# Fixed buffers for the products, rounded passes in an MLP layer, and a moved ScalarE spread in a recommendation tower

### Which function is being tuned?

```python
e = jnp.stack([tbl_0[ids[:, 0]], ..., tbl_31[ids[:, 31]]], axis=1)
...
    for i in range(n_layers):                      # two layers
        z = jnp.einsum('bhd,bmd->bhmd', h, x0).reshape(batch, H * M, dim)
        out = jnp.einsum('bcd,oc->bod', z, Ws[i]) + bs[i][None, :, None]
        out = jax.nn.relu(out)
        if i != n_layers - 1:
            h = out[:, :size // 2, :]
            finals.append(out[:, size // 2:, :])
        else:
            finals.append(out)
    return jnp.sum(jnp.concatenate(finals, axis=1), axis=-1)
...
h = jnp.concatenate([z, dense_ctx], axis=1)        # 192 + 16
h = jnp.maximum(h @ W_top1 + b_top1, 0.0)          # 208 -> 512
h = jnp.maximum(h @ W_top2 + b_top2, 0.0)          # 512 -> 256
y = h @ W_top3                                     # 256 -> 1
```

### What was edited?

Three things change. Every unit gets a fixed buffer out of seven (`HOMES`) in place of the two rings, and its product waits for the unit that lived there before; GpSimd takes the low part of ("a", 0) ahead of that of ("b", 2), and TensorE uses them in that order. In ScalarE's step the spread of h_a moves from behind the rounding of ("l0", 1) to between the roundings of ("l0", 0) and ("l0", 1). The MLP's second layer is computed with three float32r passes per tile instead of float32; for that ScalarE rounds its weights and input, and VectorE makes their low parts.

```diff
-L1_USES = [("b", 0), ("b", 1), ("b", 3), ("b", 2), ("a", 0), ("a", 1), ("a", 2), ("a", 3)]
+L1_USES = [("b", 0), ("b", 1), ("b", 3), ("a", 0), ("b", 2), ("a", 1), ("a", 2), ("a", 3)]
...
-RING_WHOLE = 4
-RING_CUT = 3
+HOMES = {("l0", 0): 0, ("b", 1): 0, ("l0", 1): 1, ("a", 0): 1, ("b", 0): 2, ("b", 3): 2,
+         ("b", 2): 3, ("a", 1): 4, ("a", 2): 5, ("a", 3): 6}
+FREE_AT_ONCE, FIRST_HOMES = 3, [3, 4, 5]
...
-        whole = [sb(f"whole{r}", [128, PAIR, COLS]) for r in range(RING_WHOLE)]
-        cut = [sb(f"cut{r}", [128, PAIR, COLS]) for r in range(RING_CUT)]
+        products = [sb(f"products{r}", [128, PAIR, COLS]) for r in range(max(HOMES.values()) + 1)]
...
                     cols = slice(m * 128, (m + 1) * 128)
-                    yield (top2[:, m, h], [(wt2_sb[:, k, cols], top1[:, k, h]) for k in range(T1 // 128)],
-                           ACT.Relu, bt2_sb[:, m:m + 1], 128)
+                    operands = [(w[:, k, cols], top1_high[k][:, h]) for k in range(T1 // 128) for w in (wt2_high, wt2_low)]
+                    operands += [(wt2_high[:, k, cols], top1_low[k][:, h]) for k in range(T1 // 128)]
+                    yield (top2[:, m, h], operands, ACT.Relu, bt2_sb[:, m:m + 1], 128)
...
                 low_part(c, ("b", 1))
+                low_part(c, ("a", 0))
                 low_part(c, ("b", 2))
-                low_part(c, ("a", 0))
...
-                if SPLIT.get(unit) == PAIR:
-                    _, last = place(cut_units, RING_CUT, c, unit)
-                    if last and last[1] in DVE_LOWS:
-                        dve.wait_ge(dve_low_made, count(dve_lows, c, last[1], last[0]))
-                    elif last:
-                        dve.wait_ge(pool_low_made, count(pool_lows, c, last[1], last[0]))
+                last = lived_there(c, unit)
+                if last is None:
+                    if HOMES[unit] >= FREE_AT_ONCE:
+                        dve.wait_ge(first_used, len(FIRST))
+                elif last[1] == ("a", 0):
+                    dve.wait_ge(pool_low_made, count(pool_lows, c, last[1], last[0]))
+                    dve.wait_ge(a0_whole_used, number(c) - last[0])
+                elif SPLIT.get(last[1]) != PAIR:
+                    dve.wait_ge(unit_used, count(order, c, last[1], last[0]))
+                elif last[1] in DVE_LOWS:
+                    dve.wait_ge(dve_low_made, count(dve_lows, c, last[1], last[0]))
                 else:
-                    _, last = place(whole_units, RING_WHOLE, c, unit)
-                    if last:
-                        dve.wait_ge(unit_used, count(order, c, last[1], last[0]))
-                    else:
-                        dve.wait_ge(first_used, len(FIRST))
+                    dve.wait_ge(pool_low_made, count(pool_lows, c, last[1], last[0]))
...
+            for n in range(TOP1_GROUPS):
...
+                dve.tensor_tensor(top1_low[m][:, h], top1[:, m, h], top1_high[m][:, h].bitcast(f32),
+                                  ALU.subtract).then_inc(top1_low_made, 1)
+                if n == TOP1_GROUPS // HALVES - 1:
+                    dve.wait_ge(wt2_high_made, 1)
+                    dve.tensor_tensor(wt2_low, wt2_sb, wt2_high.bitcast(f32), ALU.subtract).then_inc(wt2_low_made, 1)
...
                 whole_use(c, ("b", 3))
+                low_use(c, ("a", 0), acc1)
                 low_use(c, ("b", 2), acc1)
-                low_use(c, ("a", 0), acc1)
                 low_use(c, ("a", 1), acc1)
...
                     high_part(ahead(c), ("l0", 0))
-                    high_part(ahead(c), ("l0", 1))
                 if exists(after(c)):
                     spread_a(after(c))
+                if exists(ahead(c)):
+                    high_part(ahead(c), ("l0", 1))
...
+                    elif TOP_EARLY <= n < TOP1_GROUPS:
+                        k, h = top1_part(n)
+                        act.activation(to, acc_top[n % TOPS][0:m, :], func, bias=bias)
+                        act.activation(top1_high[k][:, h], acc_top[n % TOPS][0:m, :], func, bias=bias).then_inc(top_free, 1)
...
+                    if n == TOP1_GROUPS // HALVES - 1:
+                        act.activation(wt2_high, wt2_sb, ACT.Copy).then_inc(wt2_high_made, 1)
...
+            act.wait_ge(top_free, TOP_EARLY)
+            for n in range(TOP_EARLY):
+                k, h = top1_part(n)
+                act.activation(top1_high[k][:, h], top1[:, k, h], ACT.Copy).then_inc(top1_high_made, 1)
```

More of the change, by code:

```diff
@@ L88, in dlrm_tower @@
         low_one = [sb(f"low_one{r}", [128, 1, COLS], f32r) for r in range(LOW_ONES)]
-        squares = cut[RING_CUT - 1][0:FIELDS, 1, :]
+        squares = products[2][0:FIELDS, 1, :]
         squares_full = sb("squares_full", [128, PER_GROUP * DIM])
@@ L104, in dlrm_tower @@
         wt3_sb = sb("wt3_sb", [128, T2 // 128])
-        stage = whole[RING_WHOLE - 1][:, :, :].rearrange("p a (t o) -> p (a t) o", o=OUTS)
+        stage = products[6][:, :, :].rearrange("p a (t o) -> p (a t) o", o=OUTS)
         w0_stage = stage[:, 0:FULL0, :]
-        w0_mi_stage = cut[RING_CUT - 1][:, 0, 0:FULL0 * OUTS].rearrange("p (t o) -> p t o", o=OUTS)
+        w0_mi_stage = products[2][:, 0, 0:FULL0 * OUTS].rearrange("p (t o) -> p t o", o=OUTS)
         w1_stage = stage[:, FULL0:FULL0 + STAGED, :]
@@ L111, in dlrm_tower @@
         assert FULL0 + STAGED < PAIR * COLS // OUTS
-        assert BATCH == COLS and T1 // 128 <= BACK and T2 // 128 + 2 <= FRONT
+        assert BATCH == COLS and T1 // 128 <= BACK and T2 // 128 + 2 <= FRONT and T1 // 128 // PAIR == LOWS < HIGHS
         top1 = back[:, 0:T1 // 128, :]
         top2 = front[0][:, 2:2 + T2 // 128, :]
+        top1_high, top1_low = [[t[k // PAIR][:, k % PAIR, :] for k in range(T1 // 128)] for t in (high, low)]
         wt1_0 = front[0][0:FEATS0 + DENSE, 0, 0:T1]
         wt1_1 = front[0][:, 0, T1:2 * T1]
-        wt2_sb = front[0][:, 1, :].rearrange("p (k n) -> p k n", n=T2)
+        wt2_sb, wt2_high, wt2_low = [t.rearrange("p (k n) -> p k n", n=T2)
+                                     for t in (front[0][:, 1, :], high[T1 // 128 // PAIR][:, 0, :], high[T1 // 128 // PAIR][:, 1, :])]
         y_sb = x4[0:1, :]
@@ L162, in dlrm_tower @@
         unit_used = sem("unit_used")
+        a0_whole_used = sem("a0_whole_used")
         acc0_free = sem("acc0_free")
@@ L170, in dlrm_tower @@
         top_free = sem("top_free")
+        wt2_high_made = sem("wt2_high_made")
+        wt2_low_made = sem("wt2_low_made")
+        top1_high_made = sem("top1_high_made")
+        top1_low_made = sem("top1_low_made")
         y_out = sem("y_out")
@@ L204, in dlrm_tower @@
             pairs += [(k + 2, u) for u in L0 if u != "squares"] if k + 2 < CHUNKS else []
-        whole_units = [x for x in pairs if SPLIT.get(x[1]) != PAIR]
         cut_units = [x for x in pairs if SPLIT.get(x[1]) == PAIR]
@@ L216, in dlrm_tower @@
             dve_lows += [(k + 2, ("l0", 0))] if k + 2 < CHUNKS else []
-        pool_lows = [x for x in pairs if x[1] in POOL_LOWS]
+        pool_lows = [(n, ("l0", 1)) for n in (1, 2)]
+        for k in range(1, CHUNKS):
+            pool_lows += [(k, ("b", 0)), (k, ("b", 1)), (k, ("a", 0)), (k, ("b", 2))]
+            pool_lows += [(k + 2, ("l0", 1))] if k + 2 < CHUNKS else []
         def count(units, c, unit, back=0):
@@ L241, in first_slot @@
             n = (first(h, unit) - 1) % FIRST_SLOTS
-            return whole[n // HALVES0][:, :, half(n % HALVES0)]
+            return products[FIRST_HOMES[n // HALVES0]][:, :, half(n % HALVES0)]
         def first_weights(unit, e):
@@ L251, in made, with lived_there @@
         def made(c, unit):
-            if SPLIT.get(unit) == PAIR:
-                return cut[place(cut_units, RING_CUT, c, unit)[0]]
-            return whole[place(whole_units, RING_WHOLE, c, unit)[0]]
+            return products[HOMES[unit]]
+        def lived_there(c, unit):
+            return place([x for x in pairs if HOMES[x[1]] == HOMES[unit]], 1, c, unit)[1]
         def high_of(c, unit):
@@ L535, in product @@
                     dve.wait_ge(back_in, number(c) * 16)
-                if SPLIT.get(unit) == PAIR:
-                    _, last = place(cut_units, RING_CUT, c, unit)
-                    if last and last[1] in DVE_LOWS:
-                        dve.wait_ge(dve_low_made, count(dve_lows, c, last[1], last[0]))
-                    elif last:
-                        dve.wait_ge(pool_low_made, count(pool_lows, c, last[1], last[0]))
-                else:
-                    _, last = place(whole_units, RING_WHOLE, c, unit)
-                    if last:
-                        dve.wait_ge(unit_used, count(order, c, last[1], last[0]))
-                    else:
-                        dve.wait_ge(first_used, len(FIRST))
+                last = lived_there(c, unit)
[9 more added lines that the diff above has]
+                    dve.wait_ge(dve_low_made, count(dve_lows, c, last[1], last[0]))
+                else:
```

(22 more changed lines are left out.)

### What does the profiler show before the change?

The page is one execution under the profiler, slowest core; times in us unless marked ns, Lnnn a source line. Parts: engine busy times, 40 slices in busy tenths (PEclk is TensorE's granted clock), DMA queues, the critical chain, the costliest instruction groups (busy, mean ns, idle before and its releaser), DMA issues.

```text
span 1980.4 us, 28633 instructions
## 1 busy us (share of the span) xinstructions
PE 1953.0 (99%) x7222; PEld 1354.4 (68%) x7222; DVE 1907.4 (96%) x1040; ACT 1837.1 (93%) x3668; POOL 1785.7 (90%) x954
## 2 busy tenths in 40 slices
PE   7999999999999999999999999999999999999999
PEld 3577677677676776676776676676776776776764
DVE  5999999999999999999999999999999999999993
ACT  4899999999999999999999999999999999999983
POOL 3799999999999999999999999999999999999962
PEclk9999999999999999999999999999999999999999
DMA  7544544544544544544544544545445545545420
GB/s 242 194 178 172 206 177 173 206 176 174 206 175 175 205 175 174 206 172 180 196 179 174 200 174 179 193 174 189 183 180 194 182 171 197 181 171 204 178 106 0
DMA packets 103106, 355.08 MB, mean 179 GB/s; under 512 B 23537, under 2 KB 64529, under 8 KB 78898
## 3 DMA queue, kind: packets, MB, share of 16 engines
q1 hardware_dynamic: 93842, 344.90, 46.8%
q0 software_dynamic: 8192, 8.40, 1.8%
q10 hardware_dynamic: 1056, 1.59, 0.3%
HBM read 313.25 MB, written 16.78 MB: 167 GB/s over the span
## 4 chain that ended last, share of the span: by engine, by line
PE 45%; POOL 29%; issue 13%; ACT 6%; DMA 3%; DVE 3%; POOLq 0%; SPq 0%; DVEq 0%; ACTq 0%
PE acc L664 44%; POOL low L368 18%; POOL gath L355 7%; ACT high L785 3%; POOL low_one L368 3%; DMA front<-x_twice 2%; DVE whole L554 2%; ACT h_a L820 2%; ACT h_b L803 1%; POOL squares_low L376 1%; DVE cut L554 1%; PE h_b L751 1%; PE h_a L751 1%; DMA cut<-x_twice 0%; PE acc L751 0%
## 5 line engine op out<-in xcount | busy, mean ns | idle before, releaser
L368 POOL TENSOR_TENSOR low<-cut,high 128x1024 fp32r<-128x1024 f32 x504 | 1204.6, 2423 | 80.7 <-ACT high L785 76.0
L785 ACT ACTIVATE high<-cut 128x2048 fp32r<-128x2048 f32 x378 | 711.9, 1919 | 25.9 <-PE acc L664 9.9
L664 PE MATMUL acc<-whole,w_sb 128*128 128x512 f32 x1260 | 571.1, 592 | 0.0
L664 PE MATMUL acc<-high,w_high 128*128 128x512 f32 x1512 | 499.1, 411 | 8.1 <-ACT h_a L820 6.7
L664 PE MATMUL acc<-high,w_low 128*128 128x512 f32 x1512 | 468.7, 391 | 0.0
L355 POOL DMA_INDIRECT gath<-in_tables,rows_sb x256 | 380.5, 1486 | 69.8 <-issue 61.8
L664 PE MATMUL acc<-low,w_high 128*128 128x512 f32 x1512 | 432.6, 408 | 2.1 <-POOL low L368 2.1
L664 PEld LDWEIGHTS acc<-whole,w_sb 128*128 128x128 f32 x1260 | 238.0, 189 | 226.2 <-issue 211.2
L664 PEld LDWEIGHTS acc<-high,w_high 128*128 128x128 f32 x1512 | 280.7, 188 | 109.0 <-issue 43.1
L664 PEld LDWEIGHTS acc<-low,w_high 128*128 128x128 f32 x1512 | 283.8, 188 | 90.8 <-issue 21.8
L664 PEld LDWEIGHTS acc<-high,w_low 128*128 128x128 f32 x1512 | 283.8, 188 | 62.9
(11 more groups left out here) (67 smaller groups left out, 1774.5 us busy)
## 6 DMA issues: line engine op xcount, KB each, us to landing
front<-x_twice SPq DMA_DIRECT2D x126, 1024.0 KB, 5.5
back<-x_twice SPq DMA_DIRECT2D x63, 2048.0 KB, 7.6
x<-x_twice SPq DMA_DIRECT2D x63, 512.0 KB, 3.8
x_twice<-gath SPq DMA_DIRECT2D x126, 128.0 KB, 1.7
squares_parts<-squares_high SPq DMA_DIRECT2D x504, 32.0 KB, 3.5
squares_parts<-squares_low SPq DMA_DIRECT2D x252, 32.0 KB, 1.8
gath<-in_tables,rows_sb POOLq DMA_INDIRECT x256, 3.5
front<-x_twice SPq DMA_DIRECT2D x4, 512.0 KB, 6.8
```

The lines of the kernel that those rows point to most:

```text
L368: op = pool.tensor_tensor(l[:, e, :], made(c, unit)[:, e, :], h[:, e, :].bitcast(f32), ALU.subtract)
L664: last = pe.matmul(acc[:, cols], w, x[:, cols], start=start, stop=stop)
L785: act.activation(h[:, 0:n, :], made(c, unit)[:, 0:n, :], ACT.Copy).then_inc(high_made, 1)
```

### What were the times without the change?

| what | value |
|---|---|
| median of 3 runs | 1978.55 us (1976.61 to 1980.24) |
| profiled execution, its own time | 1981.98 us |
| its span | 1980.4 us |
| TensorE (PE) busy | 1953.0 us (99%) |
| VectorE (DVE) busy | 1907.4 us (96%) |
| ScalarE (ACT) busy | 1837.1 us (93%) |
| GpSimd (POOL) busy | 1785.7 us (90%) |
| chain that ended last, by engine | PE 45%, POOL 29%, issue 13%, ACT 6%, DMA 3%, DVE 3% |
| one step in the middle, from layer 0 of one chunk on TensorE (1024.99) to the next (1054.63) | 29.64 us |
| granted TensorE clock, mean | 0.999 of full speed |

### What happened to the run time?

The kernel needs nearly the same time, 0.33% more.

The changed kernel takes 1986.11 us (median of 7 runs, 1984.29 to 1987.14), the kernel before 1979.31 us beside it (7 runs, 1976.61 to 1981.28). The ratio is 1.0033, with a 95% interval of 1.0023 to 1.0042: a little slower, by 6.8 us between the medians, where 1970 us was forecast.

What follows compares the result with a forecast made beforehand. The prediction took the loop as balanced rather than bound by one engine, with only waits to win. From 1978.5 us it took 6 for the loop's waits and 2.9 for the MLP's second layer: about 1970 us, range 1961 to 1980.

Steps and rivals of the forecast that it cites:

- the loop was balanced, with only its waits to win: Mid-loop, 29.64 us a step: no one engine bounds the kernel, so the change can win only the waits still left.
- Both waits named: In the loop: the product of ("b", 2) idles 10.2 us for GpSimd, TensorE 6.7 us for the spread of h_a.
- The 6 us counted for the fixed homes: In the loop, 6 us of the 10.2 before ("b", 2)'s product counted as won, nothing for the 6.7.
- The MLP's second layer: Behind the loop, 32 float32 passes become 48 rounded ones at 0.23 us each: 13.9 to 11.0 us, 2.9 less.
- the price put on GpSimd's delay: At ("l0", 1), GpSimd's low part starts 1.65 us later; TensorE has next to no slack at ("b", 1).
- 0.6 us of lateness: GpSimd's next low parts after ("l0", 1) were forecast to run about 0.6 us later.
- no idle: Mid-loop, VectorE's products and low parts were said to follow each other without idle time.
- The strongest way to the slower side: TensorE waits 0.2 us more per step for ("b", 1), 12.6 us, less 2.9: about 1988 us; chance of slower 0.16.

### Why was the prediction wrong?

The main cause: the spread of h_a, moved ahead of the rounding of ("l0", 1), made GpSimd wait for that rounding, and GpSimd had no time to spare. Its late low part then held up VectorE's first low part of the step, that of ("a", 1), and VectorE has no gap in which to make that good. With the spread put back and all else kept, the kernel took 1969.15 us, 0.994 of the kernel before, where the changed kernel is 1.0033 of it. So the spread cost about 18 us (0.0093 of 1979), and the rest of the change gained about 11.

Point by point:

- That the loop was balanced, with only its waits to win, was right as far as it went. Both waits named went away: 10.2 us before the product of ("b", 2) fell to nothing of GpSimd's, 6.7 us for h_a to nothing. But with the spread put back TensorE's idle time there was still only 1.0 us of the 8.1, so most of the wait went without the moved spread.
- The 6 us counted for the fixed homes were somewhat low. Without the moved spread, the mean step fell from 29.87 to 29.73 us, 0.14 us in each of 63 steps, or 9 us; the new order of the low parts is in these 9 us, too. That run has everything of the change but the spread, and its 1969 us is near the forecast 1970.
- The MLP's second layer was right: 13.9 to 11.0 us, 2.9 less, was forecast; from the last pass of the first layer to the first of the third, TensorE's starts lie 14.3 us apart before and 11.4 after. (The forecast's own row, 16 passes in 7.03 us, gives 14.1 rather than 13.9.)
- The step that failed is the price put on GpSimd's delay. The prediction saw that the low part of ("l0", 1) would begin later, reckoned 0.6 us of lateness behind it, looked for harm only at TensorE's use of ("b", 1), and charged 4 us, as a smaller gain. The lateness had the right size, but came in every second step only: GpSimd waited 0.55 us there, 0.28 on average. What it had wrong is that all but 4 us of it would be absorbed. 0.28 us times 63 is 17.6 us, and the step fell by 0.26 us when the spread was put back.
- No slack was left to absorb it. In mid-loop of the kernel before, GpSimd waited 0.47 us per step, so its own list took 29.40 us of 29.87. In the changed kernel three gathers of every step were slow, where it had been 2.3 on average, and the list took 29.73 us; with the spread put back it took 29.74, without a wait. With GpSimd's work cut by 1.1 us the step is 29.67 us. Any wait put into a list longer than that is added to the step.
- The lateness did its harm at another place than the one watched. VectorE's first low part of a step ran into GpSimd's last one: 1.56 us on average in mid-loop instead of 1.21, 22 us over the loop. In the kernel before, GpSimd had been done only 0.35 us ahead of it (1016.13 against 1016.48), less than the 0.6 us reckoned. As VectorE ran from one instruction to the next, this never showed as a wait, but as busy time. In reading "no idle" as a floor, the prediction took those durations as fixed. TensorE did wait for GpSimd's low parts as well, but VectorE waited for nothing of TensorE's, so this did not set the pace.
- The strongest way to the slower side was of the right kind, GpSimd held back at ("l0", 1) in every step, with its effect at TensorE instead of VectorE. That its 1988 us lie near the measured 1986 is in part luck: it put the delay at 12.6 us where it cost about 18, and left out what the homes gained.

Two more runs say the same from other sides. The moved spread alone, put into the kernel before, made it 2.74% slower, 2035.1 us: there VectorE stopped 1.02 us in every step for the buffer that GpSimd freed late. And the changed kernel with 1.1 us less of GpSimd's work per step took 1965.6 us with the spread in its new place, although GpSimd still waited for the rounding.

What stays open: what the fixed homes and the new order did each, and what the slow gathers alone cost, since no run changed only one of them. The gathers took 409.6 us in the changed kernel and 409.3 with the spread put back, so they are not the difference between these two; but they filled GpSimd's list.

### What carries over to other kernels?

When every engine is some 90% busy or more, add up each engine's list for one step, its unavoidable gaps included, before moving work on any of them; where a list is as long as the step, a wait of 0.3 us put into it comes out as 0.3 us per step, even if the engine stands low on the page's busy shares (here 90%, the lowest of four). An order that readies one consumer earlier makes the next one later: ask what the later one feeds and how much slack that engine has. And busy time is no constant: two engines that slow each other lengthen their instructions, so compare the mean durations of the same group before and after, and not the waits alone.

### What did the runs show of the hardware?

A subtraction of two tiles in SBUF on VectorE is held up by GpSimd's subtractions. VectorE's, 1.21 us by itself, took 1.82 us when it began 0.73 us ahead of the end of GpSimd's, and ended 1.09 us behind it. VectorE's products, which read one operand in PSUM, kept their 2.28 us beside GpSimd. The Trainium skill, page "SBUF — State Buffer", section "Who interferes with whom", says that a VectorE instruction with two SBUF inputs contends with a GpSimd instruction that reads SBUF; by these numbers, the trace agrees.

The indirect gathers are held up too, and that was not expected. A gather that GpSimd issued while VectorE made a product with one operand in PSUM took 0.94 to 0.96 us; one issued while VectorE subtracted two SBUF tiles ended 0.9 us after VectorE had begun its next instruction. So it took 1.88 us when it began 0.98 us ahead of that boundary, and 3.06 us when it began 2.17 us ahead of it. One issued 0.07 us ahead of the boundary took 0.98. A shift of a tenth of a microsecond, from just ahead of a boundary to just behind it, can therefore lengthen one gather by 2 us.
